# Bounds of attention's weights read through FFN1's second half and V, with maxima on VectorE, and new engine orders for pass one

### What does this kernel compute?

```
x = x + 0.5 * ffn(layernorm(x))
x = x + attention(layernorm(x))
x = x + 0.5 * ffn(layernorm(x))

ffn(x):       gate = x @ ternary(w_gate).T;  up = x @ ternary(w_up).T
              (gate * up) @ ternary(w_down).T          (inner width 1376)
attention(x): q, k, v = rope(x @ Wq.T), rope(x @ Wk.T), x @ Wv.T   (32 heads on q, 8 on k and v, width 128)
              dt = softplus(x @ Win.T + dt_bias);  g = -dt * exp(A_log)
              G = cumsum(g) within a chunk of tokens
              y = (q k^T * exp(G_i - G_j), causal) @ (v * dt), chunks joined by a carried state
              y = rmsnorm(y) * gnorm_w * silu(x @ Wg.T);  result y @ Wo.T
```

### What does the change do?

- The sums and maxima are laid over the same steps by a table, `BY_STEP`: for each pair of tiles of FFN1's second half, each tile of the down projection, and the V tiles 2, 4 to 7 and 9 to 11, how many sums ScalarE and how many maxima VectorE takes. g's 8 maxima stand in FFN1 now (4 and 4), as do the sums of k and q; the 8 sums of o stand in V. The loads come in the order of use; those of o are issued behind pass one's first loads, five of them behind the stores of V tiles 4 to 8.
- The scales come in three batches: v and dt; k, q, g and gnorm, whose turn is behind V tile 3 and whose spread is behind tile 4; o, turned behind tile 13.
- V's weights are split at tile 3 of the down projection (GpSimd's and VectorE's first part at tile 4).
- k's weights are split behind V tile 8, q's behind tile 12, g's behind tile 14.
- `g_rows` has a place of its own; its first loads wait only for `g_stored`, and pass one's load of v waits for V's stores.
- `PROLOGUE` has new orders on all five engines; `ORDER` and `LAST` are unchanged.

```diff
 FRONT = "v", "dt"
-BACK = "k", "q", "o", "g", "n"
-STAGED = [("k", n) for n in range(2)] + [(name, n) for name in "qog" for n in range(KVH)]
-SUMMED = 2 + 2 * KVH
+BACK = "k", "q", "g", "n"
+LATE = ("o",)
+BATCHES = FRONT, BACK, LATE
+SUMMED_CHUNKS = [("k", n) for n in range(2)] + [(name, n) for name in "qo" for n in range(KVH)]
+SUMMED = len(SUMMED_CHUNKS)
 SLOTS = 3
-IN_UP = 5 + SLOTS
+BEFORE_V = 2 + 2 * KVH
+BY_STEP = [(1, 1)] * 4 + [(1, 0), (0, 1), (2, 0), (0, 1), (0, 0), (1, 1), (1, 0), (0, 1), (1, 0)] + [(1, 0)] * KVH
+UP_STEPS = FT // 2
+IN_UP = sum(a + d for a, d in BY_STEP[:UP_STEPS]) + SLOTS
+def staged_order():
+    summed, maxed = 0, 0
+    for step, (a, d) in enumerate(BY_STEP):
+        turns = [("g", n) for n in range(maxed, maxed + d)], SUMMED_CHUNKS[summed:summed + a]
+        for part in turns if step >= UP_STEPS else turns[::-1]:
+            yield from part
+        summed, maxed = summed + a, maxed + d
+STAGED = list(staged_order())
 class WeightScales:
...
         if c >= SLOTS:
-            freed = c - SLOTS + 1
-            if freed <= SUMMED:
-                sp.wait_ge(self.chunk_summed, freed)
+            used = STAGED[:c - SLOTS + 1]
+            if used[-1][0] == "g":
+                sp.wait_ge(self.g_maxed, sum(u[0] == "g" for u in used))
             else:
-                sp.wait_ge(self.g_maxed, freed - SUMMED)
+                sp.wait_ge(self.chunk_summed, sum(u[0] != "g" for u in used))
         tile, w = self.stage[c % SLOTS], self.weights[name]
...
+    def sum_step(self, act, step):
+        first = sum(a for a, _ in BY_STEP[:step])
+        for n in range(first, first + BY_STEP[step][0]):
+            self.sum_chunk(act, n)
+    def max_step(self, dve, step):
+        first = sum(d for _, d in BY_STEP[:step])
+        for n in range(first, first + BY_STEP[step][1]):
+            self.max_chunk(dve, n)
     def max_chunk(self, dve, n):
-        c = SUMMED + n
+        c = STAGED.index(("g", n))
         dve.wait_ge(self.chunk_loaded[c % SLOTS], 16 * (c // SLOTS + 1))
...
         top = self.top[1]
-        dve.wait_ge(self.chunk_summed, SUMMED)
+        dve.wait_ge(self.chunk_summed, 2 + KVH)
         dve.wait_ge(self.g_maxed, KVH)
...
         dve.reduce_max(top[:, 1:2], self.sums[:, 2:2 + KVH], AX).then_inc(self.top_ready, 1)
-        dve.reduce_max(top[:, 2:3], self.sums[:, 2 + KVH:SUMMED], AX).then_inc(self.top_ready, 1)
-        dve.reduce_max(top[:, 3:4], self.g_max[:, :], AX).then_inc(self.top_ready, 1)
-        dve.reduce_max(top[:, 4:5], gnorm, AX, apply_absolute_value=True).then_inc(self.top_ready, 1)
+        dve.reduce_max(top[:, 2:3], self.g_max[:, :], AX).then_inc(self.top_ready, 1)
+        dve.reduce_max(top[:, 3:4], gnorm, AX, apply_absolute_value=True).then_inc(self.top_ready, 1)
+    def gather_late(self, dve):
+        dve.wait_ge(self.chunk_summed, SUMMED)
+        dve.reduce_max(self.top[2][:, :], self.sums[:, 2 + KVH:SUMMED], AX).then_inc(self.top_ready, 1)
     def turn(self, pe, b, bank):
-        n = (len(FRONT), len(BACK))[b]
-        pe.wait_ge(self.top_ready, (1, 1 + n)[b])
+        n = len(BATCHES[b])
+        pe.wait_ge(self.top_ready, (1, 1 + len(BACK), 2 + len(BACK))[b])
         pe.transpose(bank[0:n, 0:P], self.top[b][:, :], self.ident[:, :]).then_inc(self.turned, 1)
...
+    def late(self, dve, bank):
+        self.powers(dve, 2, bank)
+        dve.tensor_scalar(self.inv_o[:, :], self.inv_o[:, :], self.pow2[2][:, 0:1], None,
+                          ALU.mult).then_inc(self.ready, 1)
+        dve.wait_ge(self.ready, 3)
...
             if self.first:
-                self.bounds.sum_chunk(act, i // 2)
+                self.bounds.sum_step(act, i // 2)
             copy_gate(n + 1, slots[1], self.gate_bank[slots[1]])
...
-        self.pairs(dve, lambda i, n, slots: (tile(i, n, slots[0]), tile(i + 1, n + 1, slots[1])), tile)
+        if not self.first:
+            self.pairs(dve, lambda i, n, slots: (tile(i, n, slots[0]), tile(i + 1, n + 1, slots[1])), tile)
+            return
+        for i in range(FT):
+            tile(i, FT + i, (FT + i) % 2)
+            if i % 2:
+                self.bounds.max_step(dve, i // 2)
     def inner_pool(self, pool):
...
-        for c in range(IN_UP, SUMMED + SLOTS):
+        for c in range(IN_UP, BEFORE_V):
             scales.load(sp, c)
...
         first_loads(sp)
+        for c in range(BEFORE_V, BEFORE_V + SLOTS):
+            scales.load(sp, c)
...
                          v[:, n % 4, :].rearrange("p (g e) -> p g e", g=4)).then_inc(v_stored[n % 4], 16)
-            if SUMMED + SLOTS + n < len(STAGED):
-                scales.load(sp, SUMMED + SLOTS + n)
+            if 4 <= n < 4 + KVH - SLOTS:
+                scales.load(sp, BEFORE_V + SLOTS + n - 4)
     def gpsimd(pool):
...
             after.rsqrt(pool, t)
-            if t == NT - 3:
+            if t == WV_STEP + 1:
...
-            if t == NT - 4:
+            if t == WV_STEP:
                 act.wait_ge(scales.ready, 1)
...
-                first, count = chunks_at[t]
-                for c in range(first, first + count):
-                    scales.sum_chunk(act, c)
+            scales.sum_step(act, UP_STEPS + t)
         ffn.down_scalar(act, between)
...
             v_copy(n)
+            scales.sum_step(act, UP_STEPS + NT + n - 3)
         act.wait_ge(cum_ready, 1)
...
         v_copy(8)
+        act.wait_ge(scales.ready, 2)
+        early.scalar(act, 0)
         for s in range(2):
...
             v_copy(n)
-            if n == 12:
-                act.wait_ge(scales.ready, 2)
-                early.scalar(act, 0)
+            if n < 12:
+                scales.sum_step(act, UP_STEPS + NT + n - 4)
+            elif n == 12:
+                early.scalar(act, 1)
+            elif n == 14:
                 act.wait_ge(g_stored, 16)
...
                                          in1=wv_hi[:, k, :], op0=ALU.mult, op1=ALU.subtract).then_inc(split_lo_dve, 1)
+            scales.max_step(dve, UP_STEPS + t)
         ffn.down_vector(dve, between)
         after.lo(dve, NT - 1, 1)
-        scales.max_chunk(dve, 0)
-        scales.max_chunk(dve, 1)
+        dve.wait_ge(loaded["gnorm"], 16)
...
                                      op0=ALU.mult, op1=ALU.add).then_inc(pre_added, 1)
-        scales.max_chunk(dve, 2)
+        scales.place_diagonal(dve, 1, banks["t"][0])
         dve.wait_ge(nat_ready, 1)
...
-        dve.wait_ge(loaded["gnorm"], 16)
-        scales.gather_back(dve, gnorm[:, :])
+        scales.back(dve, banks["t"][0], gnorm[:, 0:1])
         dve.wait_ge(cum_copied, 1)
...
                               first_chunks(G[:, :]), ALU.subtract))
-        scales.place_diagonal(dve, 1, banks["t"][0])
-        scales.back(dve, banks["t"][0], gnorm[:, 0:1])
         dve.wait_ge(scales.ready, 2)
         own(dve.tensor_scalar(dt_out, dt_out, scales.score_gain[:, 0:1], None, ALU.mult))
+        scales.gather_late(dve)
+        scales.place_diagonal(dve, 2, banks["t"][0])
+        scales.late(dve, banks["t"][0])
...
         project_v(3)
+        scales.turn(pe, 1, banks["t"][0])
         pe.wait_ge(pre_added, 2)
...
             project_v(n)
+            if n == 4:
+                scales.spread(pe, 1, banks["t"][0])
         pe.wait_ge(loaded["tri"], 16)
...
             project_v(n)
-            if n == 10:
-                scales.turn(pe, 1, banks["t"][0])
-            elif n == 11:
-                scales.spread(pe, 1, banks["t"][0])
+            if n == 13:
+                scales.turn(pe, 2, banks["t"][0])
+            elif n == 14:
+                scales.spread(pe, 2, banks["t"][0])
+        pe.wait_ge(scales.ready, 3)
     return Stage(sync, gpsimd, scalar, vector, tensor)
...
     "tensor": steps(
-        "R0 R1 R2 R3 R4 R5 G0 G1 R6 R7 S0 R8 S1 Y0 S2 Y1 S3 G2 S4 S5 R9 G3 G4 Y2 O0 S6 S7"),
+        "R0 R1 R2 R3 R4 R5 G0 R6 R7 S0 S1 G1 Y0 S2 R8 Y1 S3 S4 G2 S5 R9 G3 G4 Y2 O0 S6 S7"),
     "scalar": steps(
-        "W1 R0 R1 K0 R2 K1 R3 E0 R4 E1 K2 K3 R5 G0 K4 K5 R6 G1 E2 R7 E3 R8 Y0 E4 K6 E5 Y1 W3"),
+        "R0 R1 K0 R2 K1 R3 E0 R4 K2 K3 R5 E1 E2 G0 K4 K5 R6 R7 W3 Y0 G1 K6 E3 Y1 E4 E5 R8"),
     "vector": steps(
-        "W1 C0 A0 C1 A1 L0 C2 L1 A2 C3 L2 A3 C4 L3 C5 G0 A4 A5 L4 L5 C6 G1 P0 C7 A6 P1 P2 Y0 L6 Z0 A7 P3 C8 "
-        "A8 P4 Y1 G2 P5 L7 T0 C9 G3 A9 L8 L9"),
+        "W1 C0 A0 C1 L0 A1 C2 L1 C3 A2 A3 L2 C4 L3 C5 A4 A5 L4 L5 C6 P0 A6 C7 P1 G0 P2 L6 Y0 Z0 A7 P3 G1 P4 "
+        "Y1 C8 P5 G2 A8 L7 T0 G3 C9 A9 L8 L9"),
     "gpsimd": steps(
-        "M0 R0 R1 R2 M1 R3 R4 R5 R6 M2 M3 R7 R8 Y0 M4 Y1 M5 W3 R9"),
+        "R0 R1 M0 R2 R3 M1 R4 R5 R6 M2 M3 M4 Y0 R7 Y1 W3 R8 M5 R9"),
     "sync": steps(
-        "K0 Q0 R0 G0 R1 V0 O0 R2"),
+        "R0 R1 O0 G0 K0 R2 V0 Q0"),
 }
...
-    g_rows = place("g_rows", [P, 2, REP, L], F32, GATE)
+    g_rows = sb("g_rows", [P, 2, REP, L])
     tiny = lambda n, s: ctx.enter_context(nc.sbuf_tensor(n, s, F32))
...
+            if name == "o" and g == 0:
+                act.wait_ge(scales.ready, 3)
```

(5 more changed lines are left out.)

40 lines of the change are left out of this document (18 added, 22 removed).

### What does the profiler show before the change?

How to read it: one execution, slowest core, us unless ns; L and a number is a source line. 1 busy time by engine, 2 the same in 40 slices (tenths; PEclk the granted TensorE clock), 3 DMA queues, 4 the chain that set the end, 5 groups by cost and what they waited for, 6 DMA issues and landing times.

```text
span 1022.4 us, 16097 instructions
## 1 busy us (share of the span) xinstructions
PE 995.9 (97%) x5056; PEld 516.0 (50%) x5056; DVE 718.0 (70%) x1605; ACT 646.0 (63%) x1548; POOL 423.1 (41%) x399
## 2 busy tenths in 40 slices
PE   8999989879999999999999999999999999999998
PEld 6444434434555554554555555455555555544444
DVE  6875558357887888787788787788878888854111
ACT  6675764548785885777678588577767757424310
POOL 1433120246554554455455355445545535214320
PEclk9999999989999999999999999999999999999999
DMA  9375878433352434354235244434333432600001
GB/s 370 153 270 199 297 306 312 143 103 94 106 172 70 127 119 139 93 156 132 74 111 159 85 126 129 145 93 153 130 78 98 151 115 73 224 8 1 0 21 62
DMA packets 85965, 138.01 MB, mean 135 GB/s; under 512 B 7520, under 2 KB 64608, under 8 KB 78720
## 3 DMA queue, kind: packets, MB, share of 16 engines
q1 hardware_dynamic: 85888, 137.07, 41.5%
HBM read 110.04 MB, written 27.00 MB: 134 GB/s over the span
## 4 chain that ended last, share of the span: by engine, by line
PE 86%; DMA 5%; DVE 4%; ACT 2%; issue 1%; SPq 1%; POOL 1%; DVEq 0%; ACTq 0%; POOLq 0%
PE bank_u L1619 30%; PE bank_t L1619 20%; PE bank_g L1675 8%; PE bank_u L509 7%; PE bank_g L509 6%; PE bank_d L723 6%; PE bank_d L1619 6%; PE bank_g L1078 2%; PE bank_d L509 2%; DMA raw<-in_w_gate 1%; DMA z<-z_by_blocks 1%; DVE g_max L290 1%; DMA stage<-in_w_g 1%; DMA z_by_blocks<-z_blocks 1%; DMA stage<-in_w_o 1%
## 5 line engine op out<-in xcount | busy, mean ns | idle before, releaser
L1441 POOL TENSOR_TENSOR rot_sin<-rot_sin,rotary_and_mask 128x512 f32<-128x512 f32 x80 | 107.0, 1338 | 126.3 <-ACT rot_sin L1473 126.3
L1556 DVE SCALAR_TENSOR_TENSOR prob<-bank_d,stats,prob 128x128 f32<-128x128 f32 x384 | 106.9, 344 | 36.0 <-PE bank_d L1619 36.0
L1619 PE MATMUL bank_t<-ax_hi,wq_hi 128*128 128x512 f16 x256 | 98.0, 383 | 5.6 <-DVE rot_cos L1540 5.6
L1675 PEld LDWEIGHTS bank_g<-v,prob 128*128 128x128 f32 x768 | 95.7, 192 | 10.8 <-DVE prob L1556 1.7
L1619 PE MATMUL bank_u<-wo_hi,z_t_hi 128*128 128x512 f16 x256 | 97.0, 379 | 2.4 <-DVE z L1564 1.9
L1619 PE MATMUL bank_t<-ax_lo,wq_hi 128*128 128x512 f16 x256 | 98.0, 383 | 0.0
L1619 PE MATMUL bank_t<-ax_hi,wq_lo 128*128 128x512 f16 x256 | 98.0, 383 | 0.0
L1675 PE MATMUL bank_g<-v,prob 128*128 128x128 f32 x768 | 96.2, 275 | 1.2 <-DVE prob L1556 1.2
L1510 ACT ACTIVATE squares<-bank_g 128x128 f16<-128x128 f32 x256 | 66.9, 274 | 48.0 <-PE bank_g L1675 47.8
L1619 PE MATMUL bank_u<-wg_hi,ax_hi 128*128 128x512 f16 x256 | 97.0, 379 | 0.0
L1619 PE MATMUL bank_u<-wg_lo,ax_hi 128*128 128x512 f16 x256 | 97.0, 379 | 0.0
(11 more groups left out here) (208 smaller groups left out, 2321.8 us busy)
## 6 DMA issues: line engine op xcount, KB each, us to landing
g_rows<-g_rows_dram SPq DMA_DIRECT2D x32, 512.0 KB, 5.4
z_by_blocks<-z_blocks SPq DMA_DIRECT2D x62, 256.0 KB, 2.2
z<-z_by_blocks SPq DMA_DIRECT2D x248, 64.0 KB, 2.0
stage<-in_w_q SPq DMA_DIRECT2D x8, 1024.0 KB, 5.2
stage<-in_w_o SPq DMA_DIRECT2D x8, 1024.0 KB, 6.2
stage<-in_w_g SPq DMA_DIRECT2D x8, 1024.0 KB, 7.5
raw_qo<-in_w_q SPq DMA_DIRECT2D x8, 1024.0 KB, 4.7
raw_g<-in_w_g SPq DMA_DIRECT2D x8, 1024.0 KB, 5.4
```

The lines of the kernel that those rows point to most:

```text
L1441: pool.tensor_tensor(rot_b[:, n % 2, :], rot_b[:, n % 2, :], sin, ALU.mult).then_inc(sin_done.sem, 1)
L1556: last = dve.scalar_tensor_tensor(out=p, in0=s_bank[n % 2][:, h * P:(h + 1) * P], scalar=dt(g, 2 * b + kc, h), in1=p, op0=ALU.mult, op1=AL ...
L1619: last = pe.matmul(out, a(k)[i], b(k)[j], start=k == k_range[0] and n == 0, stop=k == k_range[-1] and n == 2)
L1675: last = pe.matmul(y_bank[n % 2][:, h * D:(h + 1) * D], prob[:, b % 2, m, h, :], v[:, 2 * b + kc, :], start=m == mine[0][0], stop=m == min ...
```

### How long did it take before?

| | |
|---|---|
| Median of 3 runs | 1023.83 us (1022.83 to 1025.16) |
| Profiled execution, its own time | 1024.21 us |
| Profiled execution, span from the first to the last instruction | 1022.4 us |
| Busy: TensorE, VectorE, ScalarE, GpSimd | 995.9, 718.0, 646.0, 423.1 us |
| Mean granted TensorE clock | 0.993 |
| FFN1's second half, its down projection, V, pass one from | 64, 100, 147, 200.5 us |

### Faster or slower?

The edit saved 0.59% of the run time.

| | before | after |
|---|---|---|
| Median, 6 runs each | 1024.58 us (1022.83 to 1028.83) | 1018.89 us (1017.28 to 1021.95) |
| Ratio | | 0.9941, 95% interval 0.9916 to 0.9967 |
| Profiled execution, its span | 1024.21, 1022.4 us | 1017.28, 1015.4 us |
| First matmul of pass one (rotation 0) | 200.52 us | 199.65 us |
| First matmul of pass two | 268.52 us | 261.60 us |

A forecast was written before the change was run, and what follows sets the result against it. TensorE, busy 995.9 of 1022.4 us, was taken as the bound, so only its idle time and low clock could shrink. Terms summed to -11.2 us, from 1024.2 to 1013.0, median 1012.6; forecast 1009 to 1017, range 1006 to 1019.5.

The forecast's parts named there:

- down projection: FFN1's down projection, 100 to 142 us: tile 5's transposes wait 1.4 us, tile 4's 0.5; +1.7 us (+0.2 to +4).
- V's start: First V tile: the 4.22 us gap and the slow stretch behind it go; -5.97 us.
- pre_t: V, first part: o's first sum waits for its chunk, so TensorE waits for pre_t; +2.1 us (0 to +4.5).
- V, second part: Later V tiles: waits of 0.62, 1.28 (the turn) and 1.29 us (last tile) go; -3.2 us.
- copy of cum: End of V: ScalarE's copy of cum stands behind o's fourth late-chunk sum, TensorE's transposes wait; +2.5 us (0 to +5).
- rotation 3: Pass one: rotation 3 waits 1.8 us instead of 4.88, at full clock; -5.6 us (-7.4 to -2).
- first O tile: Pass one: rotation 8's move gives the chain over z 2.6 us more; 0.5 of 1.92 us stays, -1.4 us.
- ScalarE behind the DMA queue: Rival in V: waits of 2.1 and 2.5 us grow to 4.5 each, slow stretches follow; 1021.6 us, chance 0.16.
- Everything is covered: Rival: chunks of o land in time, tile 5's normalization isn't late; 1004.4 us, partial cover up to 1009; chance 0.17.
- GpSimd and VectorE in pass one: Rival: they hinder each other; rotation 3's gap over 4 us again, with slow stretch; 1018.5 us, chance 0.12.
- Maxima exposed: Rival: the eight maxima moved from V hold up products and normalizations TensorE needs; slower, up to 1029.5 us; chance 0.07.
- The moves do nothing: Rival: rotation 3 as late as before, 1018.6 us; V's start late too, 1024.6; chance 0.04.

The follow-up runs named there:

- e4_max_earlier: The change with the maximum of g behind tile 4 of the down projection moved behind tile 3, that tile's sum behind tile 4; 1017.24 us, 0.9924 of before.
- u2_wv_late: The change with V's weights split at tile 4 of the down projection again, GpSimd's and VectorE's first part at tile 5; 1024.68 us, 1.0002 of before.
- e2_warm: The change with 14 idle matmuls on TensorE between the turn of batch 1 and its wait for pre_t; 1025.74 us, 1.0010 of before.
- e9_o_part: The change with o's first sum behind V tile 3's copy, cum's copy ahead of one sum, o's loads from V tile 3; 1013.36 us, 0.9884 of before.
- u1_old_orders: The change with the old PROLOGUE on all five engines (without ScalarE's W1), g_rows in its own place; 1023.79 us, 0.9987 of before.
- u3_place_alone: The change with g_rows back on V's slots and SyncE's attention part waiting first for V's stores, new orders kept; 1018.89 us, 0.9931 of before.
- e3_z_first: The change with SyncE's loads of z issued ahead of the last load of g_rows, in all passes; 1024.36 us, 0.9992 of before.
- e8_k_first: The change with SyncE issuing k's next weights first, then z, then the last g_rows, in all passes; 1012.67 us, 0.9888 of before.
- e10_all: The change with the edits of e4_max_earlier, e8_k_first and e9_o_part together; 1006.17 us, 0.9819 of before.
- e1_sum_later: The change with the first sum of o behind ScalarE's copy of V tile 3, so behind the two pre_t; 1017.69 us, 0.9928 of before.

### Why was the prediction right, and where it was off?

The change is faster, and 1018.89 lies in the range of 1006 to 1019.5, by 0.6 us. It does not lie in the forecast of 1009 to 1017, to which I gave 0.44. The forecast was 11.2 us, the medians gave 5.7 and the profiled execution 7.0. The terms:

| term | forecast | measured | |
|---|---|---|---|
| FFN1's second half | 0 | 0 | no new wait of TensorE there |
| down projection | +1.7 | +1.05 | 1.06 + 0.25 us for xn_attn, before 0.26; e4_max_earlier shows the maximum is the cause |
| V's start | -5.97 | -5.97 | no gap, clock 1.0; u2_wv_late brings it back |
| pre_t | +2.1 | +3.2, +3.1 | see below |
| third turn and spread | +0.6 | about +0.5 | 0.1 and 0.4 in the timeline |
| V, second part | -3.2 | -3.2 | the three waits are gone |
| copy of cum | +2.5 | +0.7 | see below |
| rotation 3 | -5.6 | -5.64 | waits 1.78 us, at full clock |
| rotation 2, second Y tile | -1.9 | -1.9 | both gone |
| first O tile | -1.4 | +1.66 | 3.58 us, not 0.5 |

The measured terms make -6.5; the rows give -7.0, and the 0.5 between them is not placed. That the time stayed in the range is in part luck: what the sum had too low (pre_t and its stretch, +4.2; the first O tile, +3.1) met what it had too high (cum, -1.8; the down projection, -0.65), and the cum term was only small because the slow stretch had already taken the time. One of my own signs of being wrong came, a slow stretch between 140 and 230 us; all of the signs of being right came too.

- **Chunk of o, pre_t.** The mechanism was the one forecast, and the chunk landed at 156.9 where 156.6 was worked out. Two errors met in that: the loads were issued from 143.3 us on, where I had them flow from 145.3, and the first stores of v, 0.26 MB each, flowed beside them, which I had left out; the queue moved 400 GB/s from 147 to 160 us, where I took 370. TensorE got there 0.7 earlier than I had it and pre_t came 0.4 later, so it waits 3.2, not 2.1. The Trainium skill's ceiling of 435 GB/s (DMA: Bandwidth & Descriptors, "Where 436 GB/s comes from") stayed above what the trace shows here, 400 over 13 us.
- **The clock behind it.** My sum had no slow stretch for gaps under 4 us; that is the step that failed in V. Behind 60 us the rows of before had only gaps up to 1.92 and from 4.22 us, and I drew the line at the upper end. "No gap of 1.92 us or less is followed by it" was a misreading besides: from 17.9 to 21 us the clock was 0.50 in the kernel before, and 13 matmuls of 128x256 took 0.38 to 0.42 us each and not 0.27, with no wait over 1.26 us in the 15 us ahead of them. Gaps of 3.13 to 3.20 us here were followed by 8 or 12 slow matmuls in all of the six profiles that have one at this place. The rival "ScalarE behind the DMA queue" had the stretch, at longer waits (4.5), and priced it at full cost. Neither was right: e2_warm shows that removing the stretch alone gains nothing, since the copy of cum sets when TensorE gets on behind V tile 8.
- **cum.** The 0.7 for 2.5 is the other half of that. Together pre_t, the stretch and cum cost 7.0 against the 4.6 of my sum, and e9_o_part removed 6.2 net, with a new 1.0 for a copy of v.
- **Rotation 3.** Right to 0.04 us. That the orders do it, and not the place of g_rows, my sum left open; u1_old_orders and u3_place_alone settle it.
- **First O tile.** This is the step that failed in pass one, by 3.1 us of the 4.2 in all. I gave the chain over z 2.6 us more because rotation 8 moves, and looked for what is late next on VectorE. I did not follow the chain's own queue: SyncE's load of g_rows between the store and the loads of z waits for exponentials that the new ScalarE order puts behind the second Y tile. And behind z stood k's weights, equally late. e3_z_first shows that z alone does not help, and e8_k_first that both together do.
- **The rivals.** "Everything is covered" (1004 to 1009) did not happen, but describes e10_all, 1006.2, where TensorE waits for no chunk of o. GpSimd and VectorE in pass one: the addition (1.74 us) and the mask (1.30) cost no more than in the forecast. That a maximum stays free of GpSimd holds here: the one at 71.37 us ran wholly beside GpSimd's low halves and took 2.28 us, as the ones with GpSimd idle did. "Maxima exposed": one of eight, for 1.06 us. "The moves do nothing" is excluded by u1_old_orders and u2_wv_late, each of which alone gives nearly all of the gain back (0.9987 and 1.0002).
- "Behind 262 us it holds none" misread TensorE's waits: the list of before has 1.35 us at 890.06, ahead of FFN2, for xn_ffn. The change has 1.17 there, so nothing hung on it.
- The runs of one kernel spread by up to 7 us, and the profiles show one possible source: a gap of 3 to 4 us at the same place is followed by a slow stretch in some profiles only. They are profiles of different kernels, so that it differs between runs of one is not shown. The gap ahead of the first O tile of the change's profile had none; the mean clocks of its six runs are 0.992 to 0.995, with 0.995 in the profiled one, which is the shortest.

### What carries over to other kernels?

When a wait is moved or shortened, look for the next thing that the same chain needs, in each queue, before booking the gain: here chunk and cum, and z and k's weights, stood one behind the other, and each edit that took away the first alone gave a fraction or a loss (-1.2 and +5.5 us in the median), while both together gave 5.5 and 6.2 us. A half clock costs time only where TensorE is the bound right behind it: here 3.1 us of slow matmuls cost nothing. And an order written by hand hangs on the least visible engine: a load that waits, in a queue of DMA issues, holds up every load behind it, so ask of each reordered step who waits for it there.

### What did the runs show of the hardware?

The length of a gap alone does not say whether TensorE's clock falls behind it. A gap of 2.94 us was followed by 7 matmuls at 1.2 GHz (u2_wv_late), one of 3.06 by none (e1_sum_later), 3.58 by none in the change and 3.60 by 8 in u3_place_alone, 3.88 by none in e2_warm and by 8 in e3_z_first. From 60 us on, no gap of 2.29 us or less was, in 12 profiles. Ahead of that, shorter ones were: in e1_sum_later the transposes right behind a wait of 1.71 us, at 12.25, took 1.11 us and not 0.66, at a granted clock of 0.52 from 12.2 to 15 us; in the change, with a wait of 1.59 at the same place, these were at full speed and 13 matmuls of 128x256 from 17.8 us on were slow. The fall does not always begin with the first matmul: behind 3.20 us in e8_k_first tile 4 was slow only from its second matmul on, at 163.17, and behind 3.88 in e3_z_first from the sixth. Where idle matmuls filled the gap (e2_warm), none followed.

VectorE's normalization took 2.50 us where it started 0.08 ahead of GpSimd's wv_lo of 2.13 us, and 0.55 alone; VectorE's own wv_lo took 3.15 us where it started 0.24 behind GpSimd's of 2.31 us (e4_max_earlier), and 1.27 alone. A maximum over 128x2048 values took 2.28 us beside GpSimd's low halves of FFN1 (71.37) and 2.27 and 2.28 in the down projection, with GpSimd idle.
